# First feed-forward stage: which engine rounds the second weight, and where its first block is stored

## The diff under test

The rounding of the second weight (`w2_quant`) moves from GpSimd to VectorE, right behind each block's `w2_scales`, and behind `rows_out(1)` for the first block. On SyncE, the first block is stored (and the third loaded) ahead of the third group's `x1_turned(2)`, the second is stored (and the fourth loaded) ahead of `x1_save(2)`, and the first transposing load stands ahead of `x1_save(3)`. GpSimd keeps the four widenings.

```diff
             x1_save(0)
+            w2_store(0)
             x1_turned(2)
             x1_save(1)
             x1_turned(3)
+            w2_store(1)
             x1_save(2)
+            w2_turned(0)
             x1_save(3)
-            w2_store(0)
-            w2_store(1)
-            w2_turned(0)
             w2_turned(1)
             w2_store(2)
             w2_turned(2)
...
-            def w2_quant(c):
-                pool.wait_ge(S["w2_scaled"], c + 1)
-                if c >= 2:
-                    pool.wait_ge(tint_out[c - 2], 16 * TERN_STORES + 16)
-                pool.tensor_scalar(w2i[:, c % 2, :], raw2[c], iw2[:, c:c + 1], None, ALU.mult).then_inc(S["w2_used"], 1)
...
-            pool.wait_ge(S["xq_tr"], 3)
-            w2_quant(0)
-            w2_quant(1)
-            w2_widen(0)
-            w2_widen(1)
-            w2_quant(2)
-            w2_quant(3)
-            w2_widen(2)
-            w2_widen(3)
+            for c in range(LB):
+                w2_widen(c)
             pool.wait_ge(S["hmax_ready"], 1)
             pool.partition_all_reduce(amg[:, 1:2], am1[:, 1:2], P, RED.max).then_inc(S["hmax_all"], 1)
...
+            def w2_quant(c):
+                v.wait_ge(S["w2_scaled"], c + 1)
+                if c >= 2:
+                    v.wait_ge(tint_out[c - 2], 16 * TERN_STORES + 16)
+                v.tensor_scalar(w2i[:, c % 2, :], raw2[c], iw2[:, c:c + 1], None, ALU.mult).then_inc(S["w2_used"], 1)
+
             rows_out(0)
             rows_widen(1)
             w2_scales(0)
             rows_out(1)
+            w2_quant(0)
             for n in range(4):
                 hid_max(n, 4 * L * n + 2 * FT * L)
                 if n == 1:
                     w2_scales(1)
+                    w2_quant(1)
...
                 if n >= 2:
                     w2_scales(n)
+                    w2_quant(n)
```

## The computation

```python
def _quant_per_tensor(x):
    scale = jnp.maximum(jnp.max(jnp.abs(x)) / QMAX, EPS)
    q = jnp.clip(jnp.round(x / scale), -QMAX, QMAX).astype(jnp.int8)
    return (q, scale)
def _quant_per_channel(w):
    scale = jnp.maximum(jnp.max(jnp.abs(w), axis=1) / QMAX, EPS)
    q = jnp.clip(jnp.round(w / scale[:, None]), -QMAX, QMAX).astype(jnp.int8)
    return (q, scale)
def _dyn_quant_linear(x, w, b):
    qx, sx = _quant_per_tensor(x)
    qw, sw = _quant_per_channel(w)
    acc = jnp.matmul(qx.astype(jnp.int32), qw.T.astype(jnp.int32))
    return acc.astype(jnp.float32) * (sx * sw) + b
h = _dyn_quant_linear(hidden_state, w1, b1)
h = jax.nn.gelu(h, approximate=False)
return _dyn_quant_linear(h, w2, b2)
x = x + jnp.tanh(g_ffn[0]) * _L0_ffn_ref(_layernorm(x, axis=-1), L0_ffn_w1, L0_ffn_b1, L0_ffn_w2, L0_ffn_b2)
```

## Where the time went without the edit

| | before |
|---|---|
| median of 3 runs | 656.94 us |
| the profiled execution | 656.62 us, span 654.7 us, granted TensorE clock 0.986 |
| TensorE busy | 610.6 us (93%) |
| VectorE busy | 544.6 us (83%) |
| ScalarE busy | 477.2 us (73%) |
| GpSimd busy | 369.9 us (56%) |
| in the chain that ended last | TensorE 55%, VectorE 12%, GpSimd 10%, issue 9%, ScalarE 8%, DMA 6% |
| of it, GpSimd's rounding of the second weight (line 668) | 3% |
| of it, the transposing loads of that weight | 2% |

### Its profile

The page is one execution under the profiler, slowest core; times in us unless marked ns, Lnnn a source line. Parts: engine busy times, 40 slices in busy tenths (PEclk is TensorE's granted clock), DMA queues, the critical chain, the costliest instruction groups (busy, mean ns, idle before and its releaser), DMA issues.

```text
span 654.7 us, 9316 instructions
## 1 busy us (share of the span) xinstructions
PE 610.6 (93%) x2769; PEld 358.9 (55%) x2798; DVE 544.6 (83%) x1060; ACT 477.2 (73%) x720; POOL 369.9 (56%) x434
## 2 busy tenths in 40 slices
PE   5999999999999997947999999999897999999997
PEld 5777777777766443423445556565443444444443
DVE  2697878899999798945679988889898998999865
ACT  4469784866647896937764376767669999999984
POOL 1589887887873468640001011113488988898961
PEclk9999999999999998987999999999999999999999
DMA  8958995999988468465708941000124656665551
GB/s 302 378 197 286 314 321 180 319 328 339 318 269 307 171 221 291 136 171 234 282 16 168 230 134 32 16 17 1 48 50 131 167 171 168 191 200 163 176 160 48
DMA packets 141972, 125.19 MB, mean 191 GB/s; under 512 B 96032, under 2 KB 103984, under 8 KB 140784
## 3 DMA queue, kind: packets, MB, share of 16 engines
q1 hardware_dynamic: 134496, 110.52, 54.9%
q10 hardware_dynamic: 7440, 14.24, 6.4%
HBM read 68.04 MB, written 33.64 MB: 155 GB/s over the span
## 4 chain that ended last, share of the span: by engine, by line
PE 55%; DVE 12%; POOL 10%; issue 9%; ACT 8%; DMA 6%; SPq 1%; ACTq 0%; POOLq 0%; DVEq 0%
PE ps L1209 21%; PE ps L1489 11%; PE ps L1505 6%; POOL turn L668 3%; PE ps L1416 3%; PE ps L1446 3%; DMA arena<-in_x 2%; ACT turn L1003 2%; PE ps L1358 2%; POOL arena L659 2%; DMA arena<-w2q_d 2%; PE ps L1464 2%; PE ps L1420 2%; PE ps L1218 1%; PE ps L1396 1%
## 5 line engine op out<-in xcount | busy, mean ns | idle before, releaser
L1209 PE MATMUL ps<-arena 128*128 128x288 f32 x640 | 160.6, 407 | 1.6 <-DVE inv_s L1675 0.8
L1209 PEld LDWEIGHTS ps<-arena 128*128 128x128 f32 x640 | 119.4, 190 | 33.7 <-DVE inv_s L1675 0.9
L1489 PE MATMUL ps<-arena 128*128 128x512 bf16 x510 | 113.4, 379 | 5.3 <-DVE arena L2068 4.0
L1489 PEld LDWEIGHTS ps<-arena 128*128 128x128 bf16 x512 | 49.6, 98 | 67.3 <-issue 4.7
L730 POOL TENSOR_TENSOR arena<-arena 128x512 f32<-128x512 f32 x64 | 80.4, 1275 | 9.7 <-DVE arena L2068 8.8
L614 POOL TENSOR_TENSOR arena<-arena 128x1024 f32<-128x1024 f32 x32 | 60.6, 1894 | 19.6 <-issue 12.3
L1358 PE MATMUL ps<-arena 128*128 128x512 bf16 x251 | 56.9, 386 | 12.9 <-DVE arena L1817 12.6
L1327 PE MATMUL ps<-arena 128*128 128x512 bf16 (+1 forms) x249 | 57.1, 386 | 3.9 <-DVE arena L1766 3.2
L1505 PE MATMUL ps<-arena 128*128 128x512 bf16 x241 | 57.1, 379 | 1.9 <-ACT arena L1117 0.7
L963 ACT ACTIVATE arena<-ps,b,s 128x512 f32<-128x512 f32 x64 | 47.3, 786 | 8.5 <-PE ps L1327 5.7
L621 POOL TENSOR_TENSOR turn<-turn 128x512 f32<-128x512 f32 x31 | 40.5, 1308 | 21.0 <-DVE turn L1652 21.0
(11 more groups left out here) (230 smaller groups left out, 1294.3 us busy)
## 6 DMA issues: line engine op xcount, KB each, us to landing
arena<-in_L_ffn_w SPq DMA_DIRECT2D x48, 512.0 KB, 6.2
arena<-kpad_d ACTq DMA_DIRECT2D x16, 512.0 KB, 7.2
hq_d<-arena SPq DMA_DIRECT2D x14, 512.0 KB, 3.1
tern_d<-late SPq DMA_DIRECT2D x24, 256.0 KB, 5.6
arena<-in_ctx SPq DMA_DIRECT2D x4, 1024.0 KB, 12.1
arena<-in_x SPq DMA_DIRECT2D x4, 1024.0 KB, 14.8
arena<-in_L_ffn_w ACTq DMA_DIRECT2D x8, 512.0 KB, 6.1
arena<-in_ctx SPq DMA_DIRECT2D x2, 2048.0 KB, 10.5
```

Of the source, the lines that this page charges most:

```text
L1209: last = pe.matmul(ps[:, 4 * s + lo, 0:NB * PAIRS], toep[:, u, (LB - 1 - lo + li) * P:(LB - lo + li) * P], kv[:, s, li, :], start=(li == 0 ...
L1489: last = pe.matmul(ps[:, bank, :], xq4T[:, s, 4 * j + k, :], w[:, k, c * L:(c + 1) * L], start=(k == 0), stop=(k == LB - 1))
```

## Forecast, written ahead of the run

It took GpSimd's late all-reduce and a mid-stage wait behind VectorE's slow widening to bound the stage; 5.9 us won less 1.0 us for a later maximum gave 4.9 us, so 652.0 us, range 646.0 to 656.0.

## Timing with the edit

New time over old: 0.9973, so close to no change.

| | before | after |
|---|---|---|
| median of 13 runs each | 656.94 us | 655.11 us |
| ratio, with its 95% interval | | 0.9973 (0.996 to 0.9986) |
| span of the profiled execution | 654.7 us | 652.7 us |
| granted TensorE clock over the span | 0.986 | 0.992 |
| GpSimd busy | 369.9 us | 349.1 us |

The kernel is faster by 1.8 us, 0.3%, where 4.9 us were forecast. The page of the kernel after: its first line, and the chain that ended last, by engine.

The account below looks back on a forecast made before the run.

Parts of the forecast that it names:

- 5.9 us won on GpSimd: Before the second matmul: with the maximum still at 285.74 us, the all-reduce ends at 292.1 us, 5.9 us earlier.
- The maximum comes about 1 us later: End of the stage: later residual stores delay gelu of the third group, and so VectorE's largest magnitude by about 1 us.
- the last residual store to land at 258 to 260 us: Ahead of the third group's gelu: the store lands then, behind 1.5 MB of weight traffic, against a first gelu at 255.28.
- TensorE runs four tiles ahead, so most of the delay returns: Middle of the stage: TensorE's lead absorbs most of gelu's delay, leaving the maximum about 1 us later.
- The 5.97 us ahead of the all-reduce stay, because they follow the wait: On GpSimd: 5.97 us still precede the all-reduce, which then ends 6.35 us after the maximum.
- a further gain: On GpSimd: the 5.97 us might hide in its new idle time, giving more than the good side's near 9 us.
- VectorE's bill, 6.0 us more and 4.8 us less: On VectorE: four added roundings cost 6.0 us; the fourth group's faster widening gives back about 4.8 us.
- the stall of TensorE behind the widening: Middle of the stage: the stall of 3.2 us or more behind the fourth group's widening could vanish.
- The other side: Residual stores land near 265 us, gelu starts 10 us later, the maximum some 8 us: about 659 us; slower 0.09.
- near 9 us: Good side for the whole kernel: with the residual stores in time, the gain is near 9 us.

## Afterwards

### Why the prediction was wrong

The forecast was 652.0 us, 4.9 us faster, from 5.9 us won on GpSimd less 1.0 us of a later maximum. Measured were 655.11 us against 656.94: the sign was right, the size 2.7 times too large. The right sign is in part luck, as two steps missed in opposite directions: the maximum came 9.9 us later than forecast, and the all-reduce followed it 5.8 us sooner than forecast.

- **The main cause.** The last store of the residual came too late and held back gelu, and with it the maximum that TensorE's second matmul waits for. Before, the maximum was ready at 285.74 us and the all-reduce was done at 297.99, as GpSimd was late. After, the maximum was ready at 296.62 and the all-reduce done at 297.14. The change removed 11.7 of 12.2 us of GpSimd's delay and lost 10.9 us again, since the residual's last store landed only near 267.8 us and gelu of the third group, which overwrites the residual, waited for it. With the second block's store, the fourth block's load and the first transposing load behind the residual stores, the same kernel took 645.7 us, 0.984 of before.
- **"The maximum comes about 1 us later" failed, and it is the step that made the forecast wrong.** I expected the last residual store to land at 258 to 260 us, and it landed near 267.8. I had counted 1.5 MB of the weight ahead of the store, but not that the first block's store and the third's load, another 1.5 MB, delay the rounded rows of the third and fourth groups and all that stands behind them in the queue: the fourth group's transposing load was issued at 248.88 us instead of 243.74. With only that first store and load left early it was still issued at 250.72, and with all of SyncE's order as before at 243.82. Nor had I counted that the transposing load of the weight would hold the queue for 8.95 us. With only that transposing load moved behind the store, gelu started 2.0 us earlier; with the second block's store and the fourth's load, 1.5 MB, moved behind it too, 7.4 us earlier.
- **"TensorE runs four tiles ahead, so most of the delay returns" failed too.** TensorE works four tiles ahead of gelu and can save no more than that: it stood idle for 8.89 us. Gelu of the third group started 12.5 us later than before, and the maximum came 10.9 us later.
- **"The 5.97 us ahead of the all-reduce stay, because they follow the wait" failed in the other direction.** They vanished behind GpSimd's idle time: the all-reduce started 0.14 us after the maximum. With two widenings put behind the all-reduce in the kernel before, it started 5.94 us after GpSimd's last rounding and 2.5 us after the maximum, so this preparation follows GpSimd's last operation and doesn't wait for the maximum. The queue's `MODIFY_POOL_CONFIG` stands at 291.6 us before and at 282.9 us after, each time where the last widening ends. The Trainium skill's page "GPSIMD Engine Reference", section "Instruction dispatch", says that the first call of a freshly loaded GpSimd kernel pays about 6 us for loading its code, without an instruction in the profile; the 5.97 and 5.94 us measured here agree. The forecast named this case, as a further gain, but left it out of the sum. Had it stayed on the path, the all-reduce would have ended near 303 us (296.62 + 6.35, an estimate), later than the 297.99 of before.
- **VectorE's bill, 6.0 us more and 4.8 us less, was nearly right.** The four roundings took 1.50, 1.29, 1.29 and 1.29 us (6.0 us in all were expected, 5.4 came), and the widening that had taken 5.57 us beside GpSimd's rounding took 0.69. The Trainium skill's page "SBUF — State Buffer", section "SBUF: two separate sides", says that VectorE and GpSimd share one port pair as an exclusive lock; the trace agrees, since the slow widening started after GpSimd's rounding and ended at 253.54 us, 0.55 us after it. But the stall of TensorE behind the widening, which the forecast thought could vanish, did not go: TensorE waited 3.35 us there instead of 3.21, now for the late transposing load. VectorE's added work cost nothing in the changed kernel: with two roundings done twice it took 655.52 us, 0.9971 of before, against 0.9973 with each done once.
- **A term was missing.** Before, TensorE came out of 12.6 us of idle time and was granted 0.68 of its clock from 300 to 304 us; after, 1.00. The start of the second matmul, 16 matmuls and six transposes, took 4.11 us instead of 5.65. That is 1.5 us, more than the 0.85 us by which the second matmul started earlier; 0.4 us of the two is lost again later, and the profiled execution is 2.0 us shorter.
- **The other side was drawn nearly as it came.** The forecast's case for a slower kernel had the stores near 265 us and the maximum 8 us later, and summed 659 us. Store and maximum came even later; what kept the kernel from being slower is the hidden preparation.

The rounding's move is worth far more than the change shows. With SyncE's order left as it was, moving it alone gave 647.36 us, 0.987 of before, or 8.9 us less, close to the forecast's "near 9 us" for stores that land in time. There, by its trace, VectorE is the bound: it has no gap from 259.2 us, when the third block's load has landed, to 288.2 us, and TensorE then waits for it for 8.3 us.

### What to carry to other kernels

When a chain is started earlier, list what its transfers now overtake in the same queue and who waits for that: a store that frees a buffer counts as much as a load. A wait taken from one engine is won only as far as the next input of the same join comes in time, so write down the arrival of each input after the change, not only of the one that is moved. Before an operation of another kind on GpSimd, leave it idle for as long as its preparation takes (6 to 7 us here), and don't alternate kinds near a wait.

### What the runs showed of the hardware

- GpSimd spends about 6 us between its last ordinary operation and the all-reduce, whether or not the input is there: 5.97 us in the kernel before, 5.94 us with two widenings put behind the all-reduce. With the second block's store and the first transposing load behind the residual stores it was 6.70 us, and the all-reduce started 0.64 us after its input; why it was longer there is open. On the way back from the all-reduce to an ordinary `TENSOR_SCALAR` it was 6.98 us. Where GpSimd is idle for longer than that anyway, as for 13.83 us in the changed kernel, this costs nothing.
- The issue of one transposing load held SyncE's queue for 1.96 us when little was in flight, and for 8.95 us right behind 2.5 MB of other transfers (a weight store of 0.5 MB, a weight load and a residual store of 1.0 MB each); two of them held it for 12.60 us when the first stood behind both last residual stores.
- Putting a store ahead of such a load in the queue doesn't make it land sooner by as much: with the first transposing load behind it the last residual store was issued 7.7 us earlier and landed 2.0 us earlier, 11.4 us after its issue. The DMA engines were full, as the stretch from 254 to 262 us of that kernel shows (the last three columns are granted clock, DMA share and GB/s):

```profile
254.00:262.00 8.00, 4.85 (x15) 1.90 (x16) 7.43 (x5) 0.00 (x0) 0.00 (x0) 0.79 0.94 318
```
